# Sixteen-head attention with one strip's maxima subtracted on ScalarE instead of VectorE

### What is the reference?

```python
x = x + _L0_xattn_ref(_layernorm(x), ctx_768, ...)      # keys: 77 context tokens per batch
...
def _attention(src, Wq, bq, Wk, bk, Wv, bv, Wo, bo):    # L3s: keys are the 128 tokens themselves
    B, T, d = src.shape
    scale = HEAD_DIM ** (-0.5)                          # HEAD_DIM = 8, NHEAD = 16
    q = (src @ Wq + bq).reshape(B, T, NHEAD, HEAD_DIM)
    k = (src @ Wk + bk).reshape(B, T, NHEAD, HEAD_DIM)
    v = (src @ Wv + bv).reshape(B, T, NHEAD, HEAD_DIM)
    scores = jnp.einsum('bqhd,bkhd->bhqk', q, k) * scale
    probs = jax.nn.softmax(scores, axis=-1)
    out = jnp.einsum('bhqk,bkhd->bqhd', probs, v).reshape(B, T, d)
    return out @ Wo + bo
```

### What was edited?

In both stages DVE subtracts the maxima for three strips (heads 0 to 11). For the fourth strip it only makes a column of minus scale times maximum for each head (`below`), ahead of its subtraction. ACT reads that strip's scores from the bank, head by head, in four exponentials with `below` as bias, ahead of the exponential of the other twelve heads. The scores of the next batch wait for DVE's subtraction, as before, and for these four exponentials.

```diff
+        below = [sb(f"below{i}", [P, 4]) for i in range(2)]
+        below_ready, last_strip_out = sem("below_ready"), sem("last_strip_out")
...
             dve.wait_ge(max_ready, g + 1)
-            top = mx[g % 2][:, :].rearrange("p (r j) -> p r j", r=4).unsqueeze(3).to_broadcast([P, 4, 4, NK])
-            dve.tensor_tensor(soft[g % 4][:, :, :].rearrange("p (r j) k -> p r j k", r=4), ps, top,
+
+            dve.tensor_scalar(below[g % 2][:, :], mx[g % 2][:, 12:16], -scale, None, ALU.mult).then_inc(below_ready, 1)
+            top = mx[g % 2][:, 0:12].rearrange("p (r j) -> p r j", r=3).unsqueeze(3).to_broadcast([P, 3, 4, NK])
+            dve.tensor_tensor(soft[g % 4][:, 0:12, :].rearrange("p (r j) k -> p r j k", r=3), ps[:, 0:3, :, :], top,
                               ALU.subtract).then_inc(shifted, 1)
...
         def exponents(act, g):
-            flat = soft[g % 4][:, :, :].rearrange("p h k -> p (h k)")
+            act.wait_ge(below_ready, g + 1)
+            for i in range(4):
+                last = act.activation(soft[g % 4][:, 12 + i, :], score_ps[:, 3, i * NK:(i + 1) * NK], ACT.Exp,
+                                      scale=scale, bias=below[g % 2][:, i:i + 1])
+            last.then_inc(last_strip_out, 1)
+            flat = soft[g % 4][:, 0:12, :].rearrange("p h k -> p (h k)")
             act.wait_ge(shifted, g + 1)
             act.activation(flat, flat, ACT.Exp, scale=scale).then_inc(exp_done, 1)
...
         def scores(pe, g):
             t, b = g // 4, g % 4
             pe.wait_ge(shifted, g)
+            pe.wait_ge(last_strip_out, g)
```

### Where does the old version spend its time?

How to read it: one execution, slowest core, us unless ns; L and a number is a source line. 1 busy time by engine, 2 the same in 40 slices (tenths; PEclk the granted TensorE clock), 3 DMA queues, 4 the chain that set the end, 5 groups by cost and what they waited for, 6 DMA issues and landing times. The chain is left out here.

```text
span 2543.7 us, 39459 instructions
## 1 busy us (share of the span) xinstructions
PE 2027.9 (80%) x14383; PEld 1422.2 (56%) x14383; DVE 1543.1 (61%) x3699; ACT 1122.9 (44%) x2212; POOL 988.8 (39%) x883
## 2 busy tenths in 40 slices
PE   5887799699999966732684789768589878879998
PEld 3666589466676743311574466546466656654443
DVE  5997422367777763459253785511288588876765
ACT  4885444144444531134241566422144466754443
POOL 3453254344333205554545752054267300002332
PEclk9997899799999978955897777889799899999999
DMA  3001378300000025977773100222232100012221
GB/s 107 2 2 35 114 217 215 119 13 12 11 9 7 2 93 190 334 239 280 225 212 98 29 16 1 101 80 83 84 104 87 39 2 2 2 35 71 75 75 46
DMA packets 127184, 220.44 MB, mean 87 GB/s; under 512 B 19782, under 2 KB 65775, under 8 KB 122425
## 3 DMA queue, kind: packets, MB, share of 16 engines
q1 hardware_dynamic: 103132, 155.77, 18.3%
q0 software_dynamic: 23872, 62.29, 9.2%
HBM read 153.05 MB, written 64.95 MB: 86 GB/s over the span
## 5 line engine op out<-in xcount | busy, mean ns | idle before, releaser
L342 POOL TENSOR_TENSOR L1x_soft<-L1x_soft,L1x_rinv 128x616 f32<-128x616 f32 x64 | 77.9, 1217 | 216.3 <-DVE L1x_rinv L271 216.1
L1953 ACT ACTIVATE L3f_hT<-banks,L3f_b 128x512 f32<-128x512 f32 x128 | 88.0, 687 | 139.2 <-PE banks L1972 132.5
L1898 DVE TENSOR_TENSOR L3f_hT<-L3f_hT,L3f_spread 128x512 f32<-128x512 f32 x128 | 100.4, 805 | 39.6 <-ACT L3f_hT L1953 37.3
L1972 PE MATMUL banks<-L3f_xT,L3f_w 128*128 128x512 f32 x256 | 121.7, 600 | 0.6 <-PEq L596 0.6
L1985 PE MATMUL banks<-L3f_hT,L3f_w 128*128 128x512 f32 x256 | 121.4, 598 | 0.0
L2459 POOL DMA_INDIRECT L0e_rows<-xn_rows,L0f_token_of x78 | 78.1, 1002 | 107.0 <-issue 62.5
L753 POOL TENSOR_TENSOR L0x_soft<-L0x_soft,L0x_rinv 128x1232 f32<-128x1232 f32 x32 | 72.0, 2249 | 104.3 <-DVE L0x_rinv L678 104.3
L2765 ACT ACTIVATE L0e_hT<-banks,L0e_w 128x256 f32<-128x256 f32 x156 | 69.1, 475 | 95.2 <-PE banks L2808 73.7
L3125 POOL DMA_INDIRECT L1o_hid<-mixed,L1f_token_of x72 | 72.9, 1013 | 89.5 <-PE banks L3159 48.3
L2459 POOL DMA_INDIRECT L1h_rows<-xn_rows,L1f_token_of x72 | 72.1, 1002 | 80.4 <-POOLq L2212 47.8
L2459 POOL DMA_INDIRECT L2e_rows<-xn_rows,L2f_token_of x64 | 64.1, 1001 | 97.0 <-POOLq L2212 39.8
(11 more groups left out here) (574 smaller groups left out, 5921.7 us busy)
## 6 DMA issues: line engine op xcount, KB each, us to landing
hidden<-L1h_hid SPq DMA_DIRECT2D x24, 768.0 KB
L0e_w<-in_L0f_w SPq DMA_DIRECT2D x39, 320.0 KB
L0e_w<-in_L0f_w SPq DMA_DIRECT2D x39, 258.0 KB
mixed<-L1m_out SPq DMA_DIRECT2D x32, 256.0 KB
L3f_spread<-L3f_gates SPq DMA_DIRECT2D x8, 1024.0 KB, 7.5
L3x_keys<-L_keys SPq DMA_DIRECT2D x6, 1232.0 KB
xn_rows<-L1f_xn_all SPq DMA_DIRECT2D x3, 2048.0 KB, 8.8
L1h_w<-in_L1f_w SPq DMA_DIRECT2D x24, 256.0 KB
```

The lines of the kernel that those rows point to most:

```text
L342: pool.tensor_tensor(tile, tile, rinv[n % 2][:, :].unsqueeze(2).to_broadcast([P, U, NK]), ALU.mult).then_inc(probs_ready, 1)
L1898: dve.tensor_tensor(tile, tile, spread[t % 2][:, e, :], ALU.mult).then_inc(weighed, 1)
L1953: act.activation(hT[m % 3][:, c, :], hid_bank[(FC * m + c) % 4][:, :], ACT.Relu, bias=b1[:, FC * e + c:FC * e + c + 1]).then_inc(hid_out, 1)
L1972: pe.matmul(hid_bank[n % 4][:, :], w1[:, e, c * P:(c + 1) * P], xT[t % 2][:, :], start=True, stop=True).then_inc(hid_ready, 1)
```

### What were the times without the change?

| | |
|---|---|
| time, median of 3 runs | 2542.74 us (2538.46 to 2543.06) |
| the profiled execution: time, span | 2545.5 us, 2543.7 us |
| busy over the whole span | PE 80%, DVE 61%, ACT 44%, POOL 39% |
| L0x, 60 to 104 us (44 us) | PE 37.84, DVE 42.28, ACT 35.79, POOL 22.41 us busy, granted clock 1.00 |
| L3s, 2105 to 2165 us (60 us) | PE 51.56, DVE 53.25, ACT 42.34, POOL 4.60 us busy, granted clock 1.00 |
| exponentials of L0x | 32 of them, starts from 28.6 to 203.7 us |
| exponentials of L3s | 32 of them, starts from 2039.6 to 2271.4 us |

### What did the forecast say?

DVE was taken as fullest, closely followed by a PE-ACT chain that the strip lengthens. Losses of 1.4 us (L0x) and 1.6 us (L3s) in 32 turns each gave 45 + 51 = 96, lowered to +90: 2633 us, range 2595 to 2672.

### Did it help?

Run time went up by 5.0%.

The changed kernel takes 2669.58 us (median of 9 runs, 2656.36 to 2680.03) against 2541.37 us (10 runs of the kernel before): the ratio is 1.0501, with a 95% interval of 1.0476 to 1.0526. It is slower by about 128 us. The profiled execution took 2662.26 us, with a span of 2660.5 us.

The account below looks back on a forecast made before the run.

Parts of the forecast that it names:

- DVE's saving buys nothing: Both stages: a quarter of DVE's subtraction goes, 0.36 us of 1.442 in L0x, without gain, as DVE waits for scores.
- The scores start after the copies and the strip: PE's next scores wait for ACT's strip: 1.7 us later in L0x, 2.0 in L3s, less slack of 0.3 and 0.4.
- the sum: Both stages' loss over 32 turns each: 45 us in L0x plus 51 in L3s, 96 us.
- The loss is the copies and the strip in series: On ACT the strip, 1.1 to 1.3 us a batch, follows the copies of units 0 and 1; PE's scores wait.
- The L3s term: L3s: scores 2.0 us later less 0.4 us slack leaves 1.6 us a turn, 51 us over 32 turns.
- A little under the sum: Whole kernel: the four exponentials may overlap more than taken, so +90 us instead of 96.
- The way to the other side: ACT reaches the strip while PE turns units 0 and 1; scores don't move, about 30 us gained, 2513 us; faster 0.04.

### Why was the prediction right, and which of its terms was too small?

The main cause of the slowdown is where the four new exponentials stand. They are queued on ACT behind its copies of units 0 and 1 (in each turn of the loop PE transposes the exponentials of an earlier batch in four units of four heads, and ACT copies each unit out), and PE can't write the next scores before they have emptied the fourth bank. With these exponentials moved to the head of ACT's turn, everything else of the change kept, the kernel took 2530.88 us instead of 2669.58; the kernel before took 2538.18 beside it. The whole loss of 128 us is gone by the place alone. About 39 us of it came in L3s by way of TensorE's clock, which fell behind the wait that the place makes.

Point by point:

- *DVE's saving buys nothing, since DVE will wait for the scores.* Right. DVE's subtraction fell from 1.442 to 1.114 us in L0x, yet in a stretch of 132 us DVE now stood idle for 26.6 us before its maxima, until the scores were there (4.0 us in the kernel before).
- *The scores start after the copies and the strip, 1.7 us later in L0x and 2.0 us in L3s, and the whole chain follows; a little of it was slack against DVE.* Right in kind. In L0x also in size: a turn went from 5.5 to 6.9 us, the 1.4 us that was forecast, and the stage grew by 43.1 us where the sum had 45. The four exponentials took 0.97 us there and 1.16 in L3s, a bit under the 1.14 and 1.25 us with which the forecast start of the scores was worked out.
- *The loss is the copies and the strip in series, in front of the scores.* Right in the main. The same four exponentials in the same place, reading a constant tile instead of the bank, so that the scores don't wait for them, took 2563.95 us: 26 us over the kernel before, as the copies of units 2 and 3 come later. The wait alone, for the copies of units 0 and 1 and with no strip, took 2580.08 us, 42 us over. Neither comes near 2669.58, nor do the two together (68 us): by stages they make 33 of the 43 us of L0x and 23 of the 82 us of L3s, and most of what is missing in L3s is the clock of the next point.
- *The L3s term, 1.6 us a turn and 51 us in all.* This is the term that was too small: L3s grew by 81.7 us. The step took PE's matmuls at their durations of before. They didn't keep them. The granted clock of the stage fell from 0.97 to 0.84, TensorE going to the lower of its two levels (1.2 instead of 2.4 GHz) for the scores and what follows them: after 1.86 us of idle time the scores took 1.64 us instead of 1.14, and eight transposes 1.91 instead of 1.04. With six matmuls that nobody reads put into that idle time in each turn of L3s, the stage had a clock of 0.98 and was 37.8 us shorter, the kernel at 2627.57 us. What is left in L3s, 43.9 us, is the chain by itself; with L0x's 43 us it makes 87, against the 96 of the sum. So of the chain by itself the L3s term was too large, 43.9 us against 51.
- *A little under the sum, to +90.* It was right for the chain (87 us) and blind to the clock, so 2633 us was forecast and 2669.58 measured. That is 2.4 us inside the upper end of the range, 2672. As nothing in the sum stood for the clock, it owes something to luck that the time still lies inside.
- *The way to the other side: ACT gets to the strip while PE is still turning units 0 and 1, and 30 us are gained.* The mechanism is real but small. With the strip first on ACT's queue the scores don't move, yet only 7 us were gained (2530.88 against 2538.18): 2.0 us in L0x and 7.2 in L3s. DVE's subtraction is shorter by 0.33 and 0.54 us a turn (1.442 to 1.112, 2.292 to 1.750), and the new small instruction puts it off by 0.08 us, which would leave 8 and 15 us in 32 turns, an estimate. That the rest is lost because the chain through PE and ACT is nearly as long as DVE's own turn is likely; it wasn't tested by itself.

The Trainium skill, in "TensorE: Matmul & The Clock Gate", section "HAM oscillation — how this bites in real kernels", tells of a kernel in which a wait in every turn of the loop lets the clock fall so that each next group of matmuls starts at half rate. The trace of L3s agrees in kind: the fall comes back after the wait in most of its turns, and filling the wait brought the stage from 0.84 to 0.98. But the waits of the kernel that the Trainium skill describes are for DMA and last 3 to 5 us; here waits of 1.86 us were enough. No such fall is seen in the changed kernel's L0x, where the wait was 1.45 us and the clock stayed at 1.00.

### What carries over to other kernels?

When work moves to an emptier engine, ask first what stands ahead of it on that engine's queue, and who waits for its end: an engine that is idle for a third of the stage (ACT in L3s of the kernel before, busy for 158 of 243 us) can still be late with everything. A bank that has to be emptied by two engines is free when the later one is done, so put the second reader where its input is first ready. And where a change opens a gap of idle time on TensorE in each turn of a loop, price the matmuls behind the gap at both clock levels; if the gap can't be closed, matmuls that nobody reads can be cheaper than the gap, as they were here by about 39 us.

### What did the runs show of the hardware?

TensorE's clock gave way to gaps that are short beside the busy time around them: about 1.9 us of waiting in turns of 8 to 11 us brought L3s to a granted clock of 0.84, while 0.8 us of waiting in L3s (scores that wait for the copies alone) left it at 0.97 and 1.45 us in L0x, in turns of about 7 us, at 1.00. L0x is not proof against it: with the strip's exponentials reading no bank, the values of some turns waited 1.55 us, and the stage was granted 0.95. The length of the wait alone doesn't decide either. In L3s of the changed kernel, after waits of 1.86, 1.86 and 1.96 us, the scores that started at 2288.81, 2296.81 and 2305.81 us took 1.14 us each and the eight transposes behind them 1.04, as at full clock. What tells these turns from the others stays open. More activity made the program faster: 180 more matmuls, which are 360 records, and about 39 us less.

Four exponentials of 77 or 128 columns back to back take 0.97 and 1.16 us, 0.24 and 0.29 us each, though a single one is recorded at 0.33 and 0.39 us: their ends overlap.

A tiny DVE instruction can be held up by POOL. In the changed kernel's L0x a DVE instruction of four columns, which takes 0.17 us in L3s, took 0.98 us and ended as POOL's product (155.92 + 2.25 = 158.17 us) ended, to within 0.03 us:

```profile
155.92 2.25 POOL L762 TENSOR_TENSOR L0x_soft<-L0x_soft,L0x_rinv 128x1232 f32<-128x1232 f32 x1 [4.64 <-DVE L0x_rinv L682]
...
157.22 0.98 DVE L656 TENSOR_SCALAR L0x_rstd<-L0x_mean_var 128x4 f32<-128x4 f32 x1
```

The Trainium skill says in "SBUF — State Buffer", section "🔬 SBUF: two separate sides", that GpSimd and VectorE, the latter in its 2-port modes or with two SBUF inputs, share a pair of SBUF ports which one of them holds for a whole instruction while the other is blocked. The 0.98 us agree with it if this instruction ran in such a mode, which the trace doesn't show. The change's own new instruction in L0x mostly escaped this (median 0.170 us of 32). It met the product once, at 35.81 us, and took 0.91 us, until the product ended. Six times it ran beside POOL's instruction of 128x4, which takes 1.02 us, and kept its 0.17 us.
